# Mamba-hybrid layer: a third pair of scan and product buffers, sums over states two states behind, halo copies on ScalarE, background work spread over more slots

### Which function is being tuned?

```python
x = x + attn_a(layernorm(x))      # linear scan over 128 channels
x = x + ffn(layernorm(x), w)      # 1024 x 1024, ternary weights
x = x + attn_b(layernorm(x))      # below
x = x + ffn(layernorm(x), w)

def attn_b(x):                                  # DI = 2048 channels, 16 states
    x_branch, z_branch = split(x @ W_in)        # 1024 -> 2 * 2048
    x_conv = silu(causal_conv4(x_branch) + conv_b)
    dt_low, Bm, Cm = split(x_conv @ W_x)        # 64, 16, 16
    dt = sigmoid(dt_low @ W_dt + b_dt) * 0.099 + 0.001
    for each time step t:                       # h is 2048 x 16
        h = exp(dt_t * A) * h + (dt_t * x_t) * B_t
        y_t = sum over the 16 states of h * C_t
    y = (y + x_conv * D) * silu(z_branch)
    return y @ W_out
```

### What was edited?

H, Z and the semaphore waits that go with them have three pairs of tiles in place of two; the C rows have three tiles in place of four, and their transfers are issued two states ahead in place of three. The sums "zs" and the column copies "cc" come two states behind the scans at the first slot, in place of one state behind at the second slot. The halo copies "hl" and "ho" of the convolution go from GpSimd to ScalarE; "ho" now reads the PSUM bank itself, which so stays taken until "ho" is done. The background tables are laid out anew, with feed-forward and output products every two slots in place of every slot. To make room, several small tiles share the place of others, and GpSimd's factor v has two tiles.

```diff
+ZL, ZH = 2, 0
+CL, CH = 2, 0
+YG = (2, 0)
...
 def ffn_table(tl, c, w, t):
     for b in range(NB):
         for h in range(2):
-            put(tl, t + 2 * b + h, ("fm", c, w, b, h))
-            put(tl, t + 2 * b + h + 1, ("fr", c, w, b, h))
-    return t + 9
+            put(tl, t + 4 * b + 2 * h, ("fm", c, w, b, h))
+            put(tl, t + 4 * b + 2 * h + 2, ("fr", c, w, b, h))
+    return t + 16
...
 def post_table(tl, c, t):
     for h in range(2):
-        t0 = t + 14 * h
+        t0 = t + 18 * h
         for b in range(NB):
-            put(tl, t0 + 2 * b, ("oa", c, h, b))
-            put(tl, t0 + 2 * b + 1, ("ob", c, h, b))
-            put(tl, t0 + 2 * b + 2, ("or", c, h, b))
+            put(tl, t0 + 4 * b, ("oa", c, h, b))
+            put(tl, t0 + 4 * b + 2, ("ob", c, h, b))
+            put(tl, t0 + 4 * b + 4, ("or", c, h, b))
...
 def heavy_table(tl, c, t):
...
         put(tl, s, ("ix", c, j), ("hl", c, j))
-        put(tl, s + 1, ("xb", c, j))
-        put(tl, s + 2, ("ho", c, j), ("cv", c, j))
+        put(tl, s + 1, ("xb", c, j), ("ho", c, j))
+        put(tl, s + 2, ("cv", c, j))
...
 def chunk_table(c, nch):
     if c > 0:
-        post_table(tl, c - 1, 6)
+        post_table(tl, c - 1, 4)
     if c + 1 < nch:
-        front_table(tl, c + 1, 52)
-        heavy_table(tl, c + 1, 142)
+        t = front_table(tl, c + 1, 58, 4)
+        heavy_table(tl, c + 1, t + 1)
...
 def order(nch):
...
         if i + 5 < len(steps):
             yield ("bB",) + steps[i + 5]
-        if i + 3 < len(steps):
-            yield ("bC",) + steps[i + 3]
         if i + 2 < len(steps):
+            yield ("bC",) + steps[i + 2]
             yield ("up",) + steps[i + 2]
         for jj in range(2):
...
-            if jj == 1 and i:
-                b = steps[i - 1]
+            if jj == ZH and i >= ZL:
+                b = steps[i - ZL]
                 if b[2] == 0:
                     yield ("dx", b[0], b[1], 0)
                     yield ("dx", b[0], b[1], 1)
                 yield ("zs",) + b
+            if jj == CH and i >= CL:
+                b = steps[i - CL]
                 if b[0] + 1 < nch:
                     yield ("cc",) + b
...
-    "ya": lambda c, b, h: ("ra", c, b, h), "ix": lambda c, j: ("xb", c, j),
+    "ya": lambda c, b, h: ("ra", c, b, h), "ix": lambda c, j: ("ho", c, j),
...
-    H = lambda s: pair(s_ring, s % 2)
-    Z = lambda s: pair(s_ring, 2 + s % 2)
+    H = lambda s: pair(s_ring, s % 3)
+    Z = lambda s: pair(s_ring, 3 + s % 3)
...
-    CB = lambda s: tile(s_ring, 18 + s % 4)
+    CB = lambda s: tile(s_ring, 22 + s % 3)
...
 (ScalarE)
+                    elif k == "hl":
+                        act.wait_ge(*after("cv", ...))            # two tiles earlier
+                        act.copy(s_xbs[j % 2][:, 0:3], s_halo[:, 4 * j:4 * j + 3]).then_inc(sem[k], 1)
+                    elif k == "ho":
+                        act.wait_ge(*after("hl", c, j))
+                        act.copy(s_halo[:, 4 * j:4 * j + 3], BANK[bank["ix", c, j]][:, TC - 3:TC]).then_inc(sem[k], 1)
 (GpSimd: both taken out; "z")
-                        if s >= 2:
-                            pool.wait_ge(*after("zs", *step(s - 2)))
+                        if s >= 3:
+                            pool.wait_ge(*after("zs", *step(s - 3)))
 (VectorE, "s")
-                        if s >= 2 and jj == 0:
-                            v.wait_ge(*after("z", *step(s - 2)))
-                            if step(s - 2)[0] + 1 < NCH:
-                                v.wait_ge(*after("cc", *step(s - 2)))
+                        if s >= 3 and jj == 0:
+                            v.wait_ge(*after("z", *step(s - 3)))
+                            if step(s - 3)[0] + 1 < NCH:
+                                v.wait_ge(*after("cc", *step(s - 3)))
```

More of the change, by code:

```diff
@@ L61, in ffn_table, with front_table @@
         for h in range(2):
-            put(tl, t + 2 * b + h, ("fm", c, w, b, h))
-            put(tl, t + 2 * b + h + 1, ("fr", c, w, b, h))
-    return t + 9
+            put(tl, t + 4 * b + 2 * h, ("fm", c, w, b, h))
+            put(tl, t + 4 * b + 2 * h + 2, ("fr", c, w, b, h))
+    return t + 16
 def post_table(tl, c, t):
     for h in range(2):
-        t0 = t + 14 * h
+        t0 = t + 18 * h
         for b in range(NB):
-            put(tl, t0 + 2 * b, ("oa", c, h, b))
-            put(tl, t0 + 2 * b + 1, ("ob", c, h, b))
-            put(tl, t0 + 2 * b + 2, ("or", c, h, b))
+            put(tl, t0 + 4 * b, ("oa", c, h, b))
+            put(tl, t0 + 4 * b + 2, ("ob", c, h, b))
+            put(tl, t0 + 4 * b + 4, ("or", c, h, b))
         for e in range(2):
-            put(tl, t0 + 7 + e, ("lw", c, 2 + 2 * h + e))
-    e = ln_table(tl, c, "D", t + 17, 2, t + 23)
-    ffn_table(tl, c, "D", e)
+            put(tl, t0 + 13 + 2 * e, ("lw", c, 2 + 2 * h + e))
+    ln_table(tl, c, "D", t + 23, 4, t + 36)
+    ffn_table(tl, c, "D", t + 46)
     for b in range(NB):
-        put(tl, e + 2 * b + 3, ("yo", c, b))
-def front_table(tl, c, t):
+        put(tl, t + 46 + 4 * b + 5, ("yo", c, b))
+def front_table(tl, c, t, step):
     for b in range(NB):
[L86 to L91, removed]
+        put(tl, t + step * b, ("xi", c, b))
+    e = ln_table(tl, c, "A", t + 5, step, t + 6 + 3 * step)
+    put(tl, e + 1, ("xp", c))
+    put(tl, e + 2, ("xs", c))
+    put(tl, e + 4, ("hab", c))
+    t = e + 6
     for b in range(NB):
@@ L95, in front_table @@
             put(tl, t + 2 * b + h + 1, ("ra", c, b, h))
-    e = ln_table(tl, c, "B", t + 3, 2, t + 9)
-    ffn_table(tl, c, "B", e)
+    ln_table(tl, c, "B", t + 3, 2, t + 9)
+    t = t + 19
+    ffn_table(tl, c, "B", t)
     for b in range(NB):
-        put(tl, e + 2 * b + 3, ("pk", c, b))
-    return ln_table(tl, c, "C", e + 3, 2, e + 10)
+        put(tl, t + 4 * b + 5, ("pk", c, b))
+    return ln_table(tl, c, "C", t + 5, 4, t + 18)
 def heavy_table(tl, c, t):
@@ L114, in heavy_table @@
     for j in range(NJ):
-        put(tl, t + j // 2, ("xd", c, j))
-    put(tl, t + 9, ("dl", c))
-    put(tl, t + 11, ("bo", c))
+        put(tl, t + j, ("xd", c, j))
+    put(tl, t + 17, ("dl", c))
+    put(tl, t + 18, ("bo", c))
 def weights_table(tl):
@@ L138, in chunk_table @@
     if c > 0:
-        post_table(tl, c - 1, 6)
+        post_table(tl, c - 1, 4)
     if c + 1 < nch:
-        front_table(tl, c + 1, 52)
-        heavy_table(tl, c + 1, 142)
+        t = front_table(tl, c + 1, 58, 4)
+        heavy_table(tl, c + 1, t + 1)
     for b in range(NB):
-        put(tl, (150 if c + 1 < nch else 62) + b, ("rl", c, b))
+        put(tl, (152 if c + 1 < nch else 75) + b, ("rl", c, b))
     for e in range(2):
@@ L150, in pair_stages @@
 def pair_stages(c, p, n, half, nch):
+    slot = 2 * n + half
     nc_, np_ = (c, p + 1) if p + 1 < NP else (c + 1, 0)
[L153 to L177, removed]
+    for jj in range(2):
+        if slot == 4 + 3 * jj:
+            yield ("zm", c, p, jj)
+        if slot == 5 + 3 * jj:
+            yield ("zt", c, p, jj)
+        if slot == 6 + 3 * jj:
+            yield ("g", c, p, jj)
+    if nc_ == nch:
+        return
+    for jj in range(2):
+        if slot == 10 + 2 * jj:
+            yield ("dm", nc_, np_, jj)
+            yield ("dd", nc_, np_, jj)
+        if slot == 11 + 2 * jj:
+            yield ("dh", nc_, np_, jj)
+        if slot == 16 + 2 * jj:
+            yield ("wz", nc_, np_, jj)
+    for jj in (1, 0):
+        if slot == 27 - 2 * jj:
+            yield ("dv", nc_, np_, jj)
+        if slot == 28 - 2 * jj:
+            yield ("dw", nc_, np_, jj)
+        if slot == 29 - 2 * jj:
+            yield ("v", nc_, np_, jj)
 def order(nch):
@@ L183, in order @@
     weights_table(tl)
-    front_table(tl, 0, 0)
+    front_table(tl, 0, 0, 2)
     heavy_table(tl, 0, 108)
@@ L197, in order @@
         yield ("bB",) + steps[s]
-        if s < 3:
+        if s < 2:
             yield ("bC",) + steps[s]
+    yield ("wz", 0, 0, 0)
+    yield ("wz", 0, 0, 1)
     yield ("e",) + steps[0] + (0,)
@@ L225, in order @@
                 yield ("u",) + steps[i + 1]
-            if jj == 0 and n == 1 and i > NST:
+            if (n, jj) == YG and i > NST:
                 for k in range(2):
-                    yield ("yg",) + steps[i - 2][:2] + (k,)
-            if jj == 1 and i:
-                b = steps[i - 1]
+                    yield ("yg",) + steps[i - 3][:2] + (k,)
+            if jj == ZH and i >= ZL:
+                b = steps[i - ZL]
                 if b[2] == 0:
@@ L234, in order @@
                 yield ("zs",) + b
+            if jj == CH and i >= CL:
+                b = steps[i - CL]
                 if b[0] + 1 < nch:
                     yield ("cc",) + b
+    for b in steps[len(steps) - ZL:-1]:
+        yield ("zs",) + b
     yield ("zs",) + steps[-1]
@@ L252 @@
     "wz": lambda st: st[3], "dd": lambda st: st[3],
-    "bB": lambda st: ((st[1] * NP + st[2]) * NST + st[3]) % 5, "bC": lambda st: st[3] % 4, "bo": lambda st: 0,
```

(73 more changed lines are left out.)

### What did one profiled run look like?

One profiled execution on the slowest core, in us unless ns is written; L12 is line 12 of the kernel. 1 busy time (PEld: TensorE's weight loads), 2 busy tenths in 40 slices (PEclk: granted clock), 3 DMA queues, 4 the chain that ended last, 5 costly groups with the idle time before them and its releaser, 6 DMA issues.

```text
span 4589.9 us, 66572 instructions; the slowest of 8 cores (4551.3 to 4589.9 us)
## 1 busy us (share of the span) xinstructions
PE 3513.8 (77%) x11394; PEld 1445.0 (31%) x11394; DVE 3668.2 (80%) x4201; ACT 2671.4 (58%) x4445; POOL 3772.1 (82%) x2401
## 2 busy tenths in 40 slices
PE   2467887878877788877878788787788778887667
PEld 1123332333323333333323333233333333332222
DVE  3158888898788878888888987888888887888984
ACT  3346765576546665576655765466655766554542
POOL 6269889788898888888898888888888888889993
PEclk8799999999999999999999999999999999999999
DMA  9845675656566465655656565565655656556553
GB/s 246 270 126 168 169 194 164 198 150 181 153 187 186 147 190 167 178 177 156 189 171 184 161 188 164 163 198 146 194 158 181 188 144 194 164 173 179 159 171 104
DMA packets 423131, 801.34 MB, mean 175 GB/s; under 512 B 47424, under 2 KB 85568, under 8 KB 415808
## 3 DMA queue, kind: packets, MB, share of 16 engines
q1 hardware_dynamic: 422720, 797.09, 59.8%
HBM read 745.01 MB, written 51.90 MB: 174 GB/s over the span
## 4 chain that ended last, share of the span: by engine, by line
PE 34%; POOL 21%; issue 21%; DVE 12%; ACT 7%; DMA 3%; SPq 1%; DVEq 1%; POOLq 1%; ACTq 0%
POOL s_ring L885 17%; PE ps_y L698 13%; DVE s_ring L1034 7%; POOL s_ring L877 3%; ACT ps_e L818 3%; PE ps_a L647 2%; DVE s_ring L1023 2%; PE ps_b L647 2%; PE ps_b L656 2%; PE ps_a L672 2%; PE ps_a L638 2%; PE ps_a L656 2%; PE ps_b L638 2%; PE ps_b L684 2%; PE ps_y L693 1%
## 5 line engine op out<-in xcount | busy, mean ns | idle before, releaser
L885 POOL TENSOR_TENSOR s_ring<-s_ring 128x1024 f32<-128x1024 f32 x1024 | 2411.0, 2355 | 577.2 <-DVE s_ring L1034 453.9
L698 PE MATMUL ps_y<-s_ring,s_ident 128*128 128x512 f32 x4096 | 2055.6, 626 | 662.6 <-POOL s_ring L885 661.7
L1034 DVE TENSOR_TENSOR_SCAN s_ring<-ps_e,s_Hcar,s_ring 128x512 f32<-128x512 f32 x1792 | 2257.3, 1273 | 301.1 <-ACT s_Hcar L823 232.6
L818 ACT ACTIVATE ps_e<-s_dt,s_Abias,s_Aneg 128x512 f32<-128x512 f32 x2048 | 1580.2, 778 | 638.9 <-DVE s_ring L1034 636.4
L877 POOL TENSOR_TENSOR s_ring<-s_v,s_ring 128x512 f32<-128x512 f32 x1024 | 1303.6, 1273 | 27.4 <-DMA s_ring<-bcr 27.4
L698 PEld LDWEIGHTS ps_y<-s_ring,s_ident 128*128 128x128 f32 x4096 | 743.4, 195 | 1590.0 <-issue 1554.6
L1023 DVE TENSOR_TENSOR s_ring<-ps_v,s_ring 128x512 f32<-128x512 f32 x1024 | 687.3, 671 | 5.2 <-DMA s_ring<-bcr 5.1
L1034 DVE TENSOR_TENSOR_SCAN s_ring<-ps_e,s_ring 128x512 f32<-128x512 f32 x256 | 308.8, 1216 | 59.0 <-ACT s_Hcar L823 36.0
L727 ACT ACTIVATE s_junk<-s_x 128x1024 bf16<-128x1024 f32 x128 | 134.6, 1052 | 199.5 <-DVE s_x L984 85.7
L693 PE MATMUL ps_y<-s_xc,s_dd 128*128 128x512 f32 x256 | 148.2, 709 | 90.7 <-DVE s_yg L1049 89.6
L656 PE MATMUL ps_b<-s_xm,s_winx 128*128 128x512 bf16 x576 | 152.3, 412 | 65.5 <-DMA s_winx<-win_t 41.2
(11 more groups left out here) (155 smaller groups left out, 2977.4 us busy)
## 6 DMA issues: line engine op xcount, KB each, us to landing
s_ring<-bcr SPq DMA_DIRECT2D x2048, 256.0 KB, 3.8
s_w<-wlin_t SPq DMA_DIRECT2D x48, 1024.0 KB, 7.5
s_winx<-win_t SPq DMA_DIRECT2D x128, 256.0 KB, 4.7
s_winz<-win_t SPq DMA_DIRECT2D x128, 256.0 KB, 4.5
s_x<-x SPq DMA_DIRECT2D x32, 512.0 KB, 5.5
park<-s_x SPq DMA_DIRECT2D x32, 512.0 KB, 5.0
s_dg<-cdiag SPq DMA_DIRECT2D x128, 128.0 KB, 4.3
s_x<-park SPq DMA_DIRECT2D x32, 512.0 KB, 6.6
```

Of the source, the lines that this page charges most:

```text
L698: last = pe.matmul(tile(ps_y, jj), s_ident[:, :], Z(step_no(c, p, n))[:, jj, :], start=False, stop=(n == NST - 1))
L818: act.activation(DA(s, jj), tile(s_dt[p % 2], jj), AF.Exp, scale=s_Aneg[:, a:a + 1], bias=s_Abias[:, a:a + 1]).then_inc(sem[k], 1)
L885: pool.tensor_tensor(Z(s), H(s), both(CB(s)), ALU.mult).then_inc(sem[k], 1)
L1034: v.tensor_tensor_scan(H(s)[:, jj, :], DA(s, jj), U(s, jj), s_Hcar[:, a:a + 1] if c else 0.0, ALU.mult, ALU.add).then_inc(sem[k], 1)
```

### How long did it take before?

| | |
|---|---|
| time, median of 3 runs | 4593.61 us (4590.37 to 4676.37) |
| profiled execution | 4591.77 us; span of its slowest core 4589.9 us |
| spans of the 8 cores | 4551.3 to 4589.9 us |
| POOL (GpSimd) busy | 3772.1 us, 82% |
| DVE (VectorE) busy | 3668.2 us, 80% |
| PE (TensorE) busy | 3513.8 us, 77% |
| ACT (ScalarE) busy | 2671.4 us, 58% |
| DMA packets' share | 59.8% on the kernel's own queue |
| "bcr" row broadcasts | 2048 of 256 KB, 3.8 us from issue to landing (median) |

### What happened to the run time?

New time over old: 0.9348, so faster.

The kernel after takes 4295.33 us (median of 4 runs, 4287.04 to 4327.66), where the kernel before takes 4593.61; the ratio is 0.9348, 95% interval 0.9316 to 0.938. The profiled execution after took 4291.78 us.

A forecast was written before the change was run, and what follows sets the result against it. The prediction took 1024 states running one behind the other as the bound, with POOL waiting for DVE's scans; about 240 us plus some 60 us off 4594 gave about 4290 us, range 4130 to 4470.

The forecast's parts named there:

- What sets the end: 1024 states one behind the other, "z" on POOL every 4.14 us against 3.53 unhindered; some 626 of 4241 us are gaps.
- The scans' waits on the column copy and on POOL: On DVE, 268.6 us behind ACT's column copy plus 90.4 us behind POOL; two thirds, about 240 us, predicted as gain.
- POOL's 120.6 us behind the sums: POOL's waits behind the sums; a third pair of products lets them come later, with no gain of its own counted.
- Some 60 us from background waits and halo copies: Halo copies leave POOL and wider slots remove DVE's waits on background products; some 60 us predicted as gain.
- The chance of faster: Whole kernel: faster by over 2% 0.80, within 2% 0.13, slower by over 2% 0.07.
- The way to the other side: ACT's two halo copies per tile and C rows' shorter lead cost 0.1 us a state beyond gains: about 4700 us.

### Why was the prediction right, and which of its terms were not?

The measured outcome, 299 us less, has two causes of about equal size. Third pairs of scan outputs and products with the later sums and copies, put alone into the kernel before, took it from 4587 to 4445 us (-142); two tiles of GpSimd's factor v came with them and were not tried apart. The tables, exchanged with all else in place, account for another 157 (4449 to 4292). The halo copies account for none.

The two gains lie in different places. This table adds up the time of the states over the 8 chunks, from the starts of "z", in us on the mean of the cores:

| states of each chunk | before | third pairs alone | after |
|---|---|---|---|
| 1 to 64, where the output and feed-forward products lie (after: up to state 67) | 2165 | 2172 | 2011 |
| 65 to 112, most of it input projection and convolution | 1606 | 1461 | 1457 |
| 113 to 128 | 456 | 450 | 461 |

Third pairs gained in states 65 to 112 alone, where 218.5 of the 268.6 us lie that the scans before waited for the column copy. The tables gained in states 1 to 64 alone. This split is that of one order: the new tables were not put into the kernel before by themselves, and with them in place two pairs of scan outputs cost 145 us.

*What sets the end.* The prediction put it at the 1024 states, with gaps that POOL spends waiting for the scans and the scans for ACT. That held. DVE works as long as before; the states' stretch went from 4241 to 3949 us, and DVE's idle time fell by 293 us, nearly the whole gain.

*The scans' waits on the column copy and on POOL, "two thirds of 359 us, about 240".* In the trace after, these waits fell by 237 us. But that is the effect of the whole change. The third pairs alone cut them by 180 us and the time by 142; with two pairs of scan outputs and the earlier column copies put back into the kernel after, the waits rose by 272 us and the time by 145. That the column copy behind ACT's background work was the largest of these waits held: with third pairs its row is gone. The step that failed is the share: the prediction let two thirds of the waits' length reach the time, and third pairs brought 142 of 359 us, two fifths. A scan that no longer waits for the column copy soon waits for a decay tile (122.8 us with the third pairs alone), and DVE waits elsewhere.

*POOL's 120.6 us behind the sums.* The prediction named the third pair of products and gave it no term. With third pairs alone POOL's wait there fell to 39.7 us; what of it reached the time is open. With two pairs of products put back and the first sum of a pair left two states behind, POOL waited 198.1 us there and the kernel took some 80 us more, but all of that loss lay at the one state of each pair that waits for this first sum. The kernel before kept no sum two states behind, so this is not the price of the third product pair.

*"Some 60 us from background waits and halo copies".* This term was mis-sized most: 157 us. The halo copies gave nothing (4292 us with them back on GpSimd), since all of POOL's 77 us of waiting for ACT at them lay ahead of the first state. The tables gave the rest. The prediction saw that the wider slots spare DVE a wait; it did not add up what TensorE has to do in a state. Two products of eight matmuls and a sum took 3.45 + 1.72 = 5.17 us, and POOL could have gone on after 3.53; one product and a sum take 3.45. A chunk has 16 products of the output projection and 16 of the two feed-forwards, two to a state before; by these rows that is 16 states of 1.64 us too much, 26 us a chunk, an estimate of 184 us over the 7 chunks whose products run under states. The 64 states of each chunk that hold these products did get shorter by 161 us with the tables (2172 to 2011 above). With the chunk's tables put back the kernel took 104 to 130 us more; moving the stages of a pair (gate and step-size products and their loads) back as well brought the loss to 157.

*The total.* The forecast of 4290 us came out at 4295 because, in the order measured, a term that was too large by about 100 us and one that was too small by about 100 us cancel. The chance of faster and the direction rest on a mechanism that the runs bear out; the closeness is, as far as the runs show, luck.

*The way to the other side.* Halo copies on ACT cost nothing that the time shows. One state less of lead for the C rows did turn into a wait, 44.2 us on POOL; with the halo copies back on GpSimd, at the same lead, it was 11.5 us and the time the same.

The Trainium skill, page Perfetto Trace Analysis, section Optimization Strategy, says that the same gap coming back on the engine that should be saturated can mean too few buffers for the next tile. The runs bear this out for one half: third pairs alone gave 142 us. The other half, gaps on POOL that are waits for the scans too, had another cause, TensorE's 5.17 us and more per state, and third pairs did not shorten those states.

### What carries over to other kernels?

Where background work is laid into the slots of a paced loop, add up for each engine what it has to do per iteration, foreground included, and compare it with the pace of the limit: here 5.17 us against 3.53, for 16 iterations of each chunk. A third buffer lets an engine be late without its consumer noticing, but a wait that goes away is worth only what no later wait takes back: here 142 us of time for 180 us of waits. Compare the time of each stretch of the loop as well as the total; here it shows that two changes gained in different places. Before a small copy is moved off the busiest engine, look up when its waits occur; 77 us of waiting in the start-up were worth nothing.

### What was not expected of the hardware?

The same transfers took longer. The kernel's queue moved 797.09 MB in 422720 packets before and after, but their share of the span rose from 59.8% of 4590 us to 74.2% of 4290, which is 16% more packet time, and a row broadcast of 256 KB landed after 5.3 us instead of 3.8. In the last chunk, where hardly anything but broadcasts is under way, this table by window shows it, the last two columns being the DMA share and GB/s; before:

```profile
4350.00:4400.00 50.00, 33.73 (x81) 12.18 (x80) 44.41 (x48) 25.32 (x34) 49.22 (x29) 1.00 0.50 161
```

and after:

```profile
4050.00:4100.00 50.00, 33.39 (x80) 12.26 (x80) 45.46 (x48) 23.77 (x32) 50.00 (x29) 1.00 0.87 163
```

The rate is nearly the same, the packets' time is 1.7 times as long, and the 28 broadcasts of each window landed after 6.3 us (median) instead of 3.4. Broadcasts landed after 4.4 to 5.2 us (medians) in the six experiments, which share the C rows' shorter ring and the new places of the tiles. Whether either is the cause was not tried.
